# Second layer of a two-layer block: who fetches the expert weights of the overflow blocks

## The chip, the cores and the metric

The kernel runs on one core of a Trainium2 chip. The metric is the time of one execution on the device in microseconds (us), the median of several runs. TensorE is called PE in the rows, VectorE DVE, ScalarE ACT, GpSimd POOL, SyncE SP. "SPq" and "POOLq" are the instruction sequencers of SyncE and GpSimd.

## The reference

1024 tokens (2 batches of 512) of 128 values go through four residual stages. The change touches the second, a mixture of eight experts of which each token uses one:

```python
def _L0_ffn_ref(x, Wg, bg, W1, b1, W2, b2):
    gate_logits = jnp.einsum('btd,de->bte', x, Wg) + bg
    gate_scores = jax.nn.softmax(gate_logits, axis=-1)
    top1_idx = jnp.argmax(gate_scores, axis=-1)
    top1_mask = jax.nn.one_hot(top1_idx, NUM_EXPERTS, dtype=x.dtype)
    top1_weight = jnp.sum(gate_scores * top1_mask, axis=-1, keepdims=True)
    h = jax.nn.silu(jnp.einsum('btd,edh->bteh', x, W1) + b1)
    o = jnp.einsum('bteh,ehd->bted', h, W2) + b2
    y = jnp.sum(o * top1_mask[..., None], axis=2) * top1_weight
    return y
...
x = x + jnp.tanh(g_xattn[0]) * _L0_xattn_ref(_layernorm(x), ctx_768, ...)
x = x + jnp.tanh(g_ffn[0]) * _L0_ffn_ref(_layernorm(x), ...)
x = x + jnp.tanh(g_xattn[1]) * _L1_xattn_ref(_layernorm(x), ctx_768, ...)
x = x + jnp.tanh(g_ffn[1]) * _L1_ffn_ref(_layernorm(x), ...)
```

Model width is 128, hidden width 512. The fourth stage holds attention and a second mixture of 32 experts.

## The kernel before, in words

Every engine has its instructions written out by hand in one program, with semaphores between them; nothing reorders them.

**The first mixture** works on blocks of 128 tokens. VectorE computes for each token a slot in a table in memory (`xs_dram`) of `NB0` = 15 blocks: blocks 0 to 7 belong to experts 0 to 7, and blocks 8 to 14 are overflow blocks, for experts that got more than 128 tokens. Which expert an overflow block belongs to is known only when the routing is done: `ids`, 128 partitions by 8, holds for overflow block m, in column m - 8, the row of the packed weights that each partition needs (first row of the expert plus the partition's number). The step that writes it is the one that brings the semaphore `b_d` to `IDS0`.

GpSimd scatters the tokens to their slots (L710). SyncE loads the 15 blocks into SBUF (L561, in `expert_blocks`). TensorE transposes them (L942) and runs, for each block i, `up(i)` (L957: four products by the first weights), and `down(i)` (L966: four products by the second weights), with ScalarE's SiLU between them (L1397). VectorE adds the bias and writes the block's result (L1730, `YSB[i]`), which raises `b_yo` to i + 1. GpSimd scatters each result block to its tokens' rows of `ys_dram` (L727), which raises `b_sb`. When all fifteen have landed, SyncE loads `ys_dram` back (L565) and VectorE adds it to the residual stream (L1751), from which everything later follows.

**The weights** of one expert are 578 KB, packed 128 partitions by 1156 values. There are `W_RING` = 8 buffers, `pack[0]` to `pack[7]` (parts of the tensors BIG, VBD and PTC). Experts 0 to 7 are loaded ahead, in the setup (L587). Overflow block m takes buffer m - 8 when block m - 8 is through, that is at `b_yo` of m - 7 or more. GpSimd fetches it by an indirect DMA (L724) that reads one row of `ids` per partition, and `up(m)` waits for it (`b_wo[m - 8]`). GpSimd's loop goes over i from 0 to 14: for i up to 6 first the fetch of weights for block i + 8, and then the scatter of block i; from i = 7 on only the scatter.

```python
                    pool.wait_ge(b_xs[i // 4], 16)
                pool.wait_ge(b_yo, i + 1)
                m = i + W_RING
                if E0 <= m < NB0:
                    pool.indirect_dma_start(pack[m % W_RING], None, rows_packed,
```

SyncE, in program order, issues the loads of the blocks (L561), waits for the fifteen scatters, issues the two loads of `ys_dram` (L565), zero fills for the second mixture (L593), and after a wait for VectorE constants of the fourth stage (L603).

Of the kernel before, what the change touches and what calls it, by code (L numbers as in the profile page):

```python
# [13 lines left out]
I32 = mybir.dt.int32  # L14
# [4 lines left out]
P = 128  # L19
# [88 lines left out]
def flamingo_two_layers(nc, t, out):  # L108
# [10 lines left out]
    TPB = SEQ // P  # L119
    NT = NB * TPB  # L120
    T = NB * SEQ
    E0, _, PACK0 = t["L0_ffn_packed"].shape
    F0 = (PACK0 - D) * P // (2 * P + 1)
    C0 = F0 // P
    NB0 = SLOTS0 // P
    W_RING = 8
    E1, _, PACK1 = t["L1_ffn_packed"].shape
    F1x2 = PACK1 - D
    TOPK = 4
# [10 lines left out]
    with ctx:  # L140
        def sb(name, shape, dt=F32):
            return ctx.enter_context(nc.sbuf_tensor(name, list(shape), dt))

        def sem(name):
            return ctx.enter_context(nc.semaphore(name))
# [71 lines left out]
        ids = sb("ids", [P, E0], U32)  # L217
# [50 lines left out]
        pack = [OA_all[:].rearrange("p b h s d -> p (b h s d)")[:, s * PACK0:(s + 1) * PACK0] for s in range(3)]  # L268
# [90 lines left out]
        experts = sb("experts", [P, E1])  # L359
# [26 lines left out]
        s_id = sem("ident_loaded")  # L386
        s_x = [sem(f"x_loaded{b}") for b in range(NB)]
        s_w0 = sem("setup_rows_loaded")
        s_w2 = sem("second_layer_weights_loaded")
        s_w1 = sem("setup_weights_loaded")  # L390
        s_b0 = sem("setup_biases_loaded")
# [28 lines left out]
        s_rl = sem("router_inputs_loaded")  # L420
        b_lg = sem("b_logits")
        b_d = sem("b_router_vector_steps")
# [4 lines left out]
        b_xs = [sem(f"b_blocks_loaded{g}") for g in range((NB0 + 3) // 4)]  # L427
        b_xp = sem("b_blocks_transposed_in_psum")
        b_xe = sem("b_blocks_transposed")
        b_w = [sem(f"b_experts_loaded{s}") for s in range(E0 // 2)]  # L430
        b_wo = [sem(f"b_expert_gathered{s}") for s in range(NB0 - E0)]
        b_up = sem("b_up_products")
        b_si = sem("b_silu")
        b_dn = sem("b_down_products")
        b_yo = sem("b_rows_out")
        b_sb = sem("b_rows_returned")
        b_yl = [sem(f"b_rows_loaded{b}") for b in range(NB)]
# [80 lines left out]
        e_ys = [sem(f"e_rows_stored{s}") for s in range(4)]  # L518
        e_yg = [sem(f"e_rows_gathered{i}") for i in range(TPB)]

        e_w, e_xs, e_yg = b_w[0:4], (b_xs[0:4], b_yl + s_x), (e_yg, b_wo[0:TPB])
        GATHERED0 = (0, 16)
        LOADS0 = 16 * 2
        LOADS1, LOADS = 16, (5, 1, 1, 1)
        LOGITS1 = (bank[2][:, 0:TPB * E1], bank[5][:, 0:TPB * E1])
# [6 lines left out]
        LOGITS0, ONE_HOT0, SLOT0, IDS0, WEIGHT0 = 3, 10, 22, 28, 31  # L532
# [15 lines left out]
        def rows_in(ap):  # L548
            return ap.rearrange("(t p) d -> p t d", p=P)

        def rows_of(b):
            return rows_in(t["x"][b])

        block = ctx.enter_context(nc.Block())


        def expert_blocks(sp):
            sp.wait_ge(b_sc, 16 * NT)
            for g in range(len(b_xs)):
                j0, j1 = 4 * g, min(4 * g + 4, NB0)  # L560
                sp.dma_start(XSB[:, j0:j1, :], xs_dram[j0 * P:j1 * P, :].rearrange("(j p) c -> p j c", p=P))\  # L561
                  .then_inc(b_xs[g], 16)
            sp.wait_ge(b_sb, 16 * NB0)
            for b in range(NB):
                sp.dma_start(YL[:, b * TPB:(b + 1) * TPB, :],  # L565
                             ys_dram[b * SEQ:(b + 1) * SEQ, :].rearrange("(t p) d -> p t d", p=P)).then_inc(b_yl[b], 16)

        @block.sync
        def _(sp):
# [18 lines left out]
            for dst, src in ((head_cols[:], t["c_head_cols"]), (repeat_ctx[:], t["c_repeat_ctx"]),  # L588
                             (own_head[:], t["c_own_head"]), (ob[:], t["L1_xattn_o_b"].partition_broadcast(P))):
                sp.dma_start(dst, src).then_inc(s_cc, 16)  # L590
            expert_blocks(sp)
            for b in range(NB):
                sp.dma_start(xs1_dram[b], t["c_zero_rows"]).then_inc(e_fz, 16)  # L593
# [81 lines left out]
        def _(pool):  # L675
# [21 lines left out]
            def values_by_head(b):  # L697

                for part in range(2):
                    src = (V1TH[:, b * LC:(b + 1) * LC].bitcast(F32), V1TL[:, b * LC:(b + 1) * LC])[part]  # L700
                    pool.tensor_tensor((VTH, VTL)[part][:, b, :].rearrange("p (h k) -> p h k", k=LC),
                                       spread(src, 1, H1), spread(head_cols[:], 2, LC), ALU.mult).then_inc(c_vt, 1)
# [10 lines left out]
            pool.wait_ge(c_vh, 2)  # L713
            values_by_head(0)
            values_by_head(1)
            rows_packed = t["L0_ffn_packed"].rearrange("e p k -> (e p) k")
            pool.wait_ge(b_d, IDS0)
            for i in range(NB0):
                if i % 4 == 0:
                    pool.wait_ge(b_xs[i // 4], 16)  # L720
                pool.wait_ge(b_yo, i + 1)
                m = i + W_RING
                if E0 <= m < NB0:
                    pool.indirect_dma_start(pack[m % W_RING], None, rows_packed,  # L724
                                            bass.IndirectOffsetOnAxis(ap=ids[:, m - E0:m - E0 + 1], axis=0),
                                            bounds_check=E0 * P - 1, oob_is_err=False).then_inc(b_wo[m - E0], 16)
                pool.indirect_dma_start(ys_dram, bass.IndirectOffsetOnAxis(ap=XSB[:, i, P:P + 1].bitcast(U32), axis=0),  # L727
                                        YSB[i], None, bounds_check=T - 1, oob_is_err=False).then_inc(b_sb, 16)
            pool.wait_ge(s_g, 1)
# [59 lines left out]
            for r in range(3 * NG):  # L789
# [29 lines left out]
                if r in (2, 8):  # L819
                    b = r // 6  # L820
# [33 lines left out]
        def _(pe):  # L854
# [90 lines left out]
            def up(i):  # L945
                s = i % W_RING
                if i < E0:
                    pe.wait_ge(b_w[i // 2], 32)
                else:
                    pe.wait_ge(b_wo[i - E0], 16)  # L950
                if i % 4 == 0:
                    pe.wait_ge(b_xe, i // 4 + 1)
                if i >= 3:
                    pe.wait_ge(b_si, i - 2)
                for c in range(C0):
                    cs = slice(c * P, (c + 1) * P)
                    mm = pe.matmul(bank[2 + i % 3][:, cs], w1_of[s][:, cs], XTS[:, i, :], start=True, stop=True)  # L957
                mm.then_inc(b_up, 1)
# [11 lines left out]
            blocks_transposed(0)  # L970
            blocks_transposed(1)
            up(0)
            up(1)
            for i in range(NB0):
                if i in (4, 8):
                    blocks_transposed(i // 4 + 1)
                if i + 2 < NB0:
                    up(i + 2)
                down(i)
# [249 lines left out]
            for q in range(NQ + 2 * TPB):  # L1229
# [31 lines left out]
                m, k = (q - 5) // 4 - 1, (q - 5) % 4  # L1261
# [317 lines left out]
        def _(dve):  # L1579
# [98 lines left out]
            count = bank[7][:, NT * E0:(NT + 1) * E0]  # L1678
# [113 lines left out]
            for u in range(NT):  # L1792
# [5 lines left out]
                b, i = u // TPB, u % TPB  # L1798
# [158 lines left out]
            for q in range(NQ + TPB):  # L1957
                if q < NQ:
                    n, i = q // TPB, q % TPB
# [25 lines left out]
                m, k = q // 4 - 1, q % 4  # L1985
# [62 lines left out]
            def combine1(b):  # L2048
                for i in range(TPB):
                    u = b * TPB + i  # L2050
                    dve.wait_ge(e_yg[b][i], GATHERED0[b] + 16 * TOPK)
                    for k in range(TOPK):
                        dve.wait_ge(s_xu, NT * 4 + TOPK * u + k if k else NT * 3 + u + 1)
                        dve.scalar_tensor_tensor(X[:, u, :], YG[b][i * TOPK + k], wt[:, u, k:k + 1], X[:, u, :],
                                                 ALU.mult, ALU.add).then_inc(s_xu, 1)

            for b in range(NB):
# [9 lines left out]
                for g in range(0 if b else 1, NG1):  # L2067
# [6 lines left out]
                    if g == 5:  # L2074
                        residual(b)
            dve.wait_ge(e_sm, 4)
            combine1(0)
            router1["weights"]()
            dve.wait_ge(e_sm, 8)
            combine1(1)  # L2080


# [28 lines left out]
```

## Time and profile before

| what | value |
|---|---|
| median of 3 runs | 478.01 us (476.27 to 479.18) |
| the profiled execution's own time | 480.53 us |
| its span in the trace | 478.7 us |
| granted TensorE clock over the span, mean | 0.864 of full |
| PE busy | 357.8 us, 75% of the span |
| DVE busy | 299.7 us, 63% |
| ACT busy | 212.9 us, 44% |
| POOL busy | 209.5 us, 44% |
| DMA | 50.62 MB, mean 106 GB/s |

Times of the trace count from the span's start. Between the span and the execution's time lie 1.83 us outside the trace. The first mixture's blocks lie between about 50 and 95 us. The "chain" is the work that ended last, followed back from the last instruction; a stretch that isn't on it can become longer by its slack at no cost.

### The profile page before, as it was taken

The page shows a single profiled execution, that of the slowest core. Times are in us where ns is not written, and L with a number is a line of the kernel's source. Part 1 is how long each engine was busy: PE and PEld are TensorE (multiplying, and loading weights), DVE is VectorE, ACT ScalarE, POOL GpSimd, SP SyncE. Part 2 cuts the span into 40 slices and gives each one's busy share as a digit, 9 for nine tenths or more (in the row PEclk, how much of TensorE's full clock was granted, in tenths as well). Part 3 has the DMA queues.
Part 4 walks back from the last instruction along what each step waited for, and adds up shares of the span by engine and source line. Part 5 has one row for each costly group of instructions (what it writes and reads, how often), then busy time and mean ns, then how long its engine had stood idle before and what let it go on. Part 6 is the DMA issues. An engine that isn't in the chain of part 4 may idle for free.

```text
span 478.7 us, 8280 instructions
## 1 busy us (share of the span) xinstructions
PE 357.8 (75%) x2689; PEld 312.1 (65%) x2689; DVE 299.7 (63%) x972; ACT 212.9 (44%) x593; POOL 209.5 (44%) x216
## 2 busy tenths in 40 slices
PE   2940598668989756898988999697997995899200
PEld 2840498537988646798878989697994664466100
DVE  4462121549857599979977897899845653134522
ACT  2210164024534215648674867665764452254200
POOL 4025867460000347636544463624761470660372
PEclk9965599959979877889998999986898999699855
DMA  3971356484000022332537127120715137131321
GB/s 98 343 246 34 96 170 211 140 290 129 0 1 1 0 61 62 78 73 51 154 78 226 45 63 188 31 58 2 230 51 177 51 117 267 47 95 70 101 60 33
DMA packets 30434, 50.62 MB, mean 106 GB/s; under 512 B 6756, under 2 KB 19423, under 8 KB 30313
## 3 DMA queue, kind: packets, MB, share of 16 engines
q1 hardware_dynamic: 23668, 36.09, 25.6%
q0 software_dynamic: 3888, 9.59, 6.6%
q10 hardware_dynamic: 2837, 4.42, 2.5%
q8 instruction: 22, 0.36, 0.3%
q14 instruction: 19, 0.16, 0.1%
HBM read 33.81 MB, written 13.55 MB: 99 GB/s over the span
## 4 chain that ended last, share of the span: by engine, by line
PE 50%; DVE 19%; issue 11%; POOL 8%; DMA 6%; ACT 3%; SPq 1%; POOLq 0%; ACTq 0%; DVEq 0%
PE top L1150 7%; PE mid L1289 6%; PE top L1309 3%; PE bank L1033 3%; PE mid L1123 2%; PE top L1198 2%; PE mid L1124 2%; PE bank L1137 2%; PE mid L957 2%; PE bank L1217 2%; PE top L1298 2%; PE top L966 2%; POOL W2L L841 1%; DVE BIG L1826 1%; PE bank L1189 1%
## 5 line engine op out<-in xcount | busy, mean ns | idle before, releaser
L797 POOL TENSOR_TENSOR BIG<-BIG 128x512 f32<-128x512 f32 x21 | 26.8, 1274 | 40.5 <-DVE BIG L1826 38.4
L832 POOL DMA_INDIRECT xs_dram<-XR,slot x32 | 32.2, 1007 | 20.8 <-DVE slot L1933 10.8
L1289 PE MATMUL mid<-BIG,VBD 128*64 (+1 forms) x256 | 36.1, 429 | 3.4 <-ACT VBD L1491 3.0
L1518 ACT ACTIVATE XNS<-XNS,nm 128x256 f32<-128x256 f32 x64 | 32.1, 506 | 11.0 <-DVE nm L1971 10.9
L1518 ACT ACTIVATE YT<-YT,nm 128x128 f32<-128x128 f32 (+1 forms) x64 | 28.6, 449 | 17.8 <-DVE nm L1971 17.8
L1124 PE MATMUL mid<-HL,HH 128*128 128x256 f32 (+1 forms) x128 | 36.1, 302 | 0.0
L688 POOL TENSOR_SCALAR ve<-mv 128x4 f32<-128x4 f32 x8 | 1.8, 230 | 77.1 <-DVE mv L1589 77.1
L802 POOL TENSOR_TENSOR W2H<-BIG,HH 128x512 fp32r<-128x512 f32 x16 | 20.4, 1275 | 31.6 <-ACT HH L1454 31.6
L1150 PE MATMUL top<-BIG,PTC 128*128 128x64 f32 x224 | 31.0, 282 | 3.8 <-ACT PTC L1502 3.6
L1150 PEld LDWEIGHTS top<-BIG,PTC 128*128 128x128 f32 x224 | 29.4, 203 | 5.8 <-ACT PTC L1502 5.4
L1150 PE MATMUL top<-VBD,PTC 128*128 128x64 f32 x224 | 30.9, 282 | 1.1 <-ACT PTC L1502 1.0
L1150 PEld LDWEIGHTS top<-VBD,PTC 128*128 128x128 f32 x224 | 29.6, 204 | 1.9 <-ACT PTC L1502 1.9
L1966 DVE CUSTOM_DVE_ANT_0 XNS<-mid,own_head 128x256 f32<-128x256 f32 x64 | 24.4, 418 | 9.3 <-PE mid L1124 9.2
L1289 PEld LDWEIGHTS mid<-BIG,VBD 128*64 128x64 f32 x256 | 18.9, 153 | 15.7 <-issue 10.2
L2039 DVE TENSOR_TENSOR PTC<-mid,PTC 128x256 f32<-128x256 f32 x32 | 13.3, 422 | 25.1 <-ACT PTC L1542 24.6
L811 POOL TENSOR_TENSOR HL<-BIG,W2L 64x512 fp32r<-64x512 f32 x16 | 22.4, 1403 | 13.9 <-ACT W2L L1458 13.4
L1123 PE MATMUL mid<-W2L,VTH 128*128 128x256 f32 (+1 forms) x64 | 21.0, 347 | 9.2 <-POOL HL L811 4.4
L1124 PEld LDWEIGHTS mid<-HL,HH 128*128 128x128 f32 x128 | 27.2, 212 | 0.1
L1971 DVE SCALAR_TENSOR_TENSOR nm<-mD,nsink 128x2 f32<-128x2 f32 x64 | 24.5, 383 | 2.2
L1542 ACT ACTIVATE PTC<-mid 128x256 f32<-128x256 f32 x32 | 12.3, 384 | 30.1 <-PE mid L1289 30.1
L1502 ACT COPY PTC<-bank 128x512 f32<-128x512 f32 x32 | 18.7, 583 | 14.5 <-PE bank L1137 14.4
L1826 DVE SCALAR_TENSOR_TENSOR BIG<-BIG,qkv_bias,own_head 128x512 f32<-128x512 f32 x24 | 23.2, 967 | 0.0
(358 smaller groups left out, 1068.9 us busy)
## 6 DMA issues: line engine op xcount, KB each, us to landing
ys_dram<-W ACTq DMA_DIRECT2D x16, 256.0 KB, 2.1
BIG<-in_L_ffn_packed_dram SPq DMA_DIRECT2D x5, 578.0 KB, 9.3
VTH<-HH SPq DMA_DIRECT2D x16, 128.0 KB, 2.3
VTH<-W2H SPq DMA_DIRECT2D x16, 128.0 KB, 2.4
VTL<-HH SPq DMA_DIRECT2D x16, 128.0 KB, 2.3
VTL<-W2H SPq DMA_DIRECT2D x16, 128.0 KB, 2.4
BIG<-in_L_ffn_packed_dram SPq DMA_DIRECT2D x5, 384.0 KB, 4.1
BIG<-in_L_ffn_packed_dram SPq DMA_DIRECT2D x1, 1728.0 KB, 8.0
```

Of the source, the lines that this page charges most:

```text
L797: pool.tensor_tensor(TS[:, r % 2], T1[:, r % 2], T2[:, r % 2], ALU.add).then_inc(d_ts, 1)
L802: pool.tensor_tensor(QL[:, n % 2], TS[:, r % 2], QH[:, n % 4].bitcast(F32), ALU.subtract)\
L811: ins = pool.tensor_tensor(KL[q][rows_, n % 2], TS[rows_, r % 2], KHH[rows_, n % 2].bitcast(F32), ALU.subtract)
L832: pool.indirect_dma_start(xs1_dram[b], bass.IndirectOffsetOnAxis(ap=slot1[:, u, k:k + 1], axis=0), XR[:, u, :], None, bounds_check=SLOTS1 ...
L1123: pe.matmul(o, UQ[n % 4][:, hd, tk], KHH[:, G % 2, keys], start=True, stop=False)
L1124: mm = pe.matmul(o, QH[:, n % 4, tk], KL[hd][:, G % 2, keys], start=False, stop=True)
L1150: mm = pe.matmul(o, PT[:, q % 2, (2 * hd + kb) * P:(2 * hd + kb + 1) * P], VS[b][:, i - 1 + kb, g * DH:(g + 1) * DH], start=(kb == 0 or i ...
L1289: mm = pe.matmul(bank[2 + n % 3][h * HALF:(h + 1) * HALF, j * F1x2:(j + 1) * F1x2], XST[G % 3][:, x0:x0 + HALF], up_weights(p, h), start=T ...
L1518: ins = act.activation(pr, pr, ACT.Exp, bias=nm[:, n % 2, i, hd:hd + 1], scale=DH ** -0.5, accum_out=lD[:, n % 2, i, hd:hd + 1])
L1826: dve.scalar_tensor_tensor(T2[:, r % 2], T2[:, r % 2], qkv_bias[:, col + 1:col + 2], sinT, ALU.add, ALU.mult).then_inc(d_t, 1)
L1966: ins = dve.tensor_tensor_reduce(SM[q % 4][:, at], bank[2 + q % 2][:, at], window[:, k0:256], 1.0, -3e38, ALU.add, ALU.max, mD[:, q % 4, h ...
L1971: dve.scalar_tensor_tensor(nm[:, n % 2, i, :], mD[:, q % 4, :], -DH ** -0.5, nsink[:, 2 * c:2 * c + 2], ALU.mult, ALU.min).then_inc(d_nm, 1)
```

## The change

The seven fetches of weights for the overflow blocks move from GpSimd to SyncE. SyncE waits until `ids` is written, reads the first partition's seven row numbers into registers, and then issues for each block an ordinary DMA of 128 consecutive rows from that register's row, after the same condition on `b_yo` as before. GpSimd's loop keeps its scatters and loses its wait for `ids`. The semaphores of the fetches become two new ones and five of the setup that are no longer in use, with the counts that these already hold; the last gathers of the second mixture (`e_yg`) get semaphores of their own in place of shared ones.

```diff
-        b_wo = [sem(f"b_expert_gathered{s}") for s in range(NB0 - E0)]
+        b_wo = list(zip((sem("b_first_overflow"), sem("b_next_overflow"), s_id, s_w0, s_w1, s_b0, s_rl),
+                        (0, 0, 16, 96, 64, 96, 64)))
...
-        e_w, e_xs, e_yg = b_w[0:4], (b_xs[0:4], b_yl + s_x), (e_yg, b_wo[0:TPB])
-        GATHERED0 = (0, 16)
+        e_w, e_xs, e_yg = b_w[0:4], (b_xs[0:4], b_yl + s_x), (e_yg, [sem(f"e_last_rows_gathered{i}") for i in range(TPB)])
...
+            sp.wait_ge(b_d, IDS0)
+            rows0 = nc.values_load_multi_w_load_instructions(ids[0:1, 0:NB0 - E0].bitcast(I32), engines=(mybir.EngineType.SP,),
+                                                             min_val=0, max_val=(E0 - 1) * P,
+                                                             skip_runtime_bounds_check_because=IN_EXPERTS)[1]
+            rows_packed = t["L0_ffn_packed"].rearrange("e p k -> (e p) k")
+            for m in range(E0, NB0):
+                sp.wait_ge(b_yo, m - W_RING + 1)
+                sp.dma_start(pack[m % W_RING], rows_packed[bass.ds(rows0[m - E0], P), :]).then_inc(b_wo[m - E0][0], 16)
             sp.wait_ge(b_sb, 16 * NB0)
...
-            rows_packed = t["L0_ffn_packed"].rearrange("e p k -> (e p) k")
-            pool.wait_ge(b_d, IDS0)
             for i in range(NB0):
                 if i % 4 == 0:
                     pool.wait_ge(b_xs[i // 4], 16)
                 pool.wait_ge(b_yo, i + 1)
-                m = i + W_RING
-                if E0 <= m < NB0:
-                    pool.indirect_dma_start(pack[m % W_RING], None, rows_packed,
-                                            bass.IndirectOffsetOnAxis(ap=ids[:, m - E0:m - E0 + 1], axis=0),
-                                            bounds_check=E0 * P - 1, oob_is_err=False).then_inc(b_wo[m - E0], 16)
                 pool.indirect_dma_start(ys_dram, bass.IndirectOffsetOnAxis(ap=XSB[:, i, P:P + 1].bitcast(U32), axis=0),
                                         YSB[i], None, bounds_check=T - 1, oob_is_err=False).then_inc(b_sb, 16)
...
-                    pe.wait_ge(b_wo[i - E0], 16)
+                    pe.wait_ge(b_wo[i - E0][0], b_wo[i - E0][1] + 16)
...
-                    dve.wait_ge(e_yg[b][i], GATHERED0[b] + 16 * TOPK)
+                    dve.wait_ge(e_yg[b][i], 16 * TOPK)
```

On GpSimd, in the loop over result blocks: before, the last three fetches (into BIG, VBD and VBD) stand between scatters to `ys_dram`. `b_rows_out` is the semaphore `b_yo`, `b_blocks_loaded` is `b_xs`.

```order
L724 DMA BIG<-in_L_ffn_packed_dram,ids 128x1156 [waits b_rows_out,b_blocks_loaded1]
L727 DMA ys_dram<-W,BIG 1024x128
L724 DMA VBD<-in_L_ffn_packed_dram,ids 128x1156 [waits b_rows_out]
L727 DMA ys_dram<-W,BIG 1024x128
L724 DMA VBD<-in_L_ffn_packed_dram,ids 128x1156 [waits b_rows_out]
L727 DMA ys_dram<-W,BIG 1024x128
L727 DMA ys_dram<-W,BIG 1024x128 [waits b_rows_out]
```

The same loop now, from the tokens' values by head (L711) on:

```order
L711 TENSOR_TENSOR VTL<-V1TL,head_cols 128x1232
L730 DMA ys_dram<-W,BIG 1024x128 [waits b_rows_out,b_blocks_loaded0]
L730 DMA ys_dram<-W,BIG 1024x128 [waits b_rows_out] x3
L730 DMA ys_dram<-W,BIG 1024x128 [waits b_rows_out,b_blocks_loaded1]
L730 DMA ys_dram<-W,BIG 1024x128 [waits b_rows_out] x3
```

All fetches are gone from it, and each scatter carries its own wait for its block's result.

On SyncE, between the loads of the blocks and the loads of `ys_dram`, before:

```order
L561 DMA BIG<-xs_dram 128x4x132 [waits b_tokens_dispatched]
L561 DMA BIG<-xs_dram 128x4x132 x2
L561 DMA BIG<-xs_dram 128x3x132
L565 DMA X<-ys_dram 128x4x128 [waits b_rows_returned]
L565 DMA X<-ys_dram 128x4x128
```

and now (`b_router_vector_steps` is `b_d`; five pairs of an ISA instruction with the wait and a DMA into BIG stand in a row, of which the last is shown):

```order
L563 DMA BIG<-xs_dram 128x3x132
L566 TENSOR_LOAD ids [waits b_router_vector_steps]
L572 ISA [waits b_rows_out]
L572 DMA BIG<-in_L_ffn_packed_dram 128x1156
L572 ISA [waits b_rows_out]
L572 DMA VBD<-in_L_ffn_packed_dram 128x1156
L572 ISA [waits b_rows_out]
L572 DMA VBD<-in_L_ffn_packed_dram 128x1156
L575 DMA X<-ys_dram 128x4x128 [waits b_rows_returned]
```

SyncE gets the register load and seven fetches, all ahead of its wait for the fifteen scatters.

## Rows read from the trace of the kernel before

**Rows 1.** The page: the chain that ended last, shares by engine

```profile
PE 50%; DVE 19%; issue 11%; POOL 8%; DMA 6%; ACT 3%; SPq 1%; POOLq 0%; ACTq 0%; DVEq 0%
```

**Rows 2.** The chain, 62 to 101 us: start us, us, what

```profile
62.33 0.89 PE mid L957 x8
63.22 0.89 PE top L966 x8
...
75.04 5.64 DMA VBD<-in_L_ffn_packed_dram,ids
...
83.67 2.69 PE top L966 x24
...
86.39 0.30 DVE W L1730
...
87.95 0.97 POOL ys_dram L727
...
89.23 2.10 DMA ys_dram<-W,BIG
...
91.35 2.80 DMA X<-ys_dram
...
94.17 1.14 DVE X L1751 x4
...
100.66 2.09 PE bank L999 x2
```

**Rows 3.** GpSimd's fetches (L724) and scatters (L727): min/median/max ns, first and last start

```profile
L724 POOL DMA_INDIRECT BIG<-in_L_ffn_packed_dram,ids x5: 1032/1035/1078, 61.8 to 72.4; - x5
DMA to landing us min/median/max: 4.5/5.0/5.6
L727 POOL DMA_INDIRECT ys_dram<-W,BIG x15: 966/978/1013, 63.2 to 89.2; - x15
```

**Rows 4.** Timeline: start us, us, engine line operation, [idle before, releaser]

```profile
60.58 0.29 DVE L1730 TENSOR_TENSOR W<-top,BIG 128x128 f32<-128x128 f32 x1 [4.16 <-PE top L966]
61.81 1.08 POOL L724 DMA_INDIRECT BIG<-in_L_ffn_packed_dram,ids  x1 [3.67 <-DVE W L1730]
69.64 0.97 PEld L957 LDWEIGHTS mid<-BIG 128*128 128x128 f32 x8
77.67 0.97 PEld L957 LDWEIGHTS mid<-BIG 128*128 128x128 f32 x8 [0.48 <-DMA BIG<-in_L_ffn_packed_dram,ids]
80.72 0.97 PEld L957 LDWEIGHTS mid<-BIG,VBD 128*128 128x128 f32 x8 [1.19 <-DMA VBD<-in_L_ffn_packed_dram,ids]
91.01 1.03 DVE L1741 TENSOR_TENSOR VBD<-bank,own_head 128x512 f32<-128x512 f32 x2 [0.20 <-PE bank L985]
98.83 1.15 PE L887 MATMUL bank<-ident,XN 128*128 128x128 f32 x4 [7.26 <-DVE XN L1595]
```

**Rows 5.** SyncE's waits; the writer of `ids`; TensorE's idle time at a register load

```profile
SPq L565 <- DMA ys_dram<-W,BIG: 38.6, 1, 38.6
L1709 DVE TENSOR_SCALAR ids<-ends,XNS x1: 230/230/230, 39.4 to 39.4; 128x8 uint32<-128x8 f32 x1
405.79 0.81 PE L1217 MATMUL bank<-ident,HH 128*128 128x128 f32 x4 [2.98 <-issue]
```

**Rows 6.** SyncE's transfers of weights: count, KB each, us to landing

```profile
BIG<-in_L_ffn_packed_dram SPq DMA_DIRECT2D x5, 384.0 KB, 4.1
BIG<-in_L_ffn_packed_dram SPq DMA_DIRECT2D x1, 960.0 KB, 5.2
PTC<-in_L_ffn_packed_dram SPq DMA_DIRECT2D x1, 578.0 KB, 15.5
```

**Rows 7.** Windows: stretch, busy of PE, PEld, DVE, ACT, POOL, PEclk, DMA share, GB/s

```profile
20.00:30.00 10.00, 4.46 (x30) 3.51 (x28) 8.67 (x40) 1.96 (x4) 2.51 (x4) 0.86 1.04 382
95.00:96.00 1.00, 0.00 (x0) 0.00 (x0) 1.00 (x6) 0.00 (x0) 0.00 (x0) 0.75 1.50 524
109.00:110.00 1.00, 0.52 (x3) 0.27 (x2) 0.97 (x3) 0.24 (x1) 0.00 (x0) 0.93 1.03 343
```

More of the change, by code:

```diff
@@ L552, in rows_of @@
             return rows_in(t["x"][b])
+        IN_EXPERTS = "VectorE counts 0 or more experts and takes min(count, E0 - 1) * P"
         block = ctx.enter_context(nc.Block())
```

## The prediction

> **What bounds the kernel now.** I read the page's chain first: half of it is TensorE and 8% GpSimd [rows 1], so GpSimd's work is on the path somewhere. Then the chain in order of time around the first mixture [rows 2]. TensorE alternates `up` and `down`, 0.89 us each, a period of 1.78 us per block. Where the overflow blocks begin, the chain leaves TensorE and goes through GpSimd's queue and a DMA of weights (75.04, 5.64 us); at the end it goes from VectorE's last result, ready at 86.39 + 0.30 = 86.69, to GpSimd, whose last scatter starts only at 89.23, to the scatter's landing (2.10), the load of the returned rows (2.80) and VectorE's residual add at 94.17. The reader is to see two losses with one cause. GpSimd issues 7 fetches and 15 scatters in a row, and it is late. The first loss is on TensorE: in the timeline it waits for weights ahead of `up(12)` and `up(13)`, 0.48 and 1.19 us of idle weight loading [rows 4]. Since a group of weight loads shows 0.97 us but the next one starts 0.89 after it, each wait costs 0.08 more: 0.56 + 1.27 = 1.83 us. The second loss is GpSimd's backlog: 89.23 - 86.69 = 2.54 us from the last result to the issue of its scatter.
>
> **GpSimd's part.** Removed: 7 fetches of 1.03 us [rows 3] and a gap of 0.30 us each (scatters follow each other every 89.23 - 87.95 = 1.28 us for 0.97 us of work [rows 2]). That is 7 x 1.33 = 9.3 us of GpSimd, but it comes out mostly as idle time; on the path lies only what follows. The fifteen scatters remain, each after its own result. How soon a scatter starts after a result for which GpSimd waits, one row shows: the first result is ready at 60.58 + 0.29 = 60.87 and the first fetch's DMA instruction starts at 61.81 [rows 4], 0.94 us after. I take 0.94; below it lies 0 (a sequencer that has prepared the scatter beforehand), which I keep for the range.
>
> **TensorE's part.** With weights in time the 1.83 us of waits go. `up(8)` starts at 69.64 with buffer 0 free at 60.87: a fetch has 8.77 us until it stalls anything. For the last, block 14, the buffer is free with the seventh result, about 72.0 (60.87, six periods of 1.78, and my estimate of 0.4 for the block transposes between), and `up(14)` would start a period behind `up(13)`, at 80.72 + 1.78 - 1.83 = 80.67: 8.6 us.
>
> **SyncE's part.** Added: one register load of seven numbers and seven DMA issues. SyncE sits idle for the 38.6 us up to its load of the returned rows at 91.35 [rows 2, 5], from 52.7 on, so this lies in idle time; queued behind it are only those loads of `ys_dram`, the zero fills and constants, and the last fetch is issued at about 72, long before the scatters are through. `ids` is written at 39.4 us. The price of the register load isn't in SyncE's rows; the nearest is TensorE's, where 31 such numbers go with 2.98 us of idle time [rows 5], some 0.1 us each. Seven come to 0.7 us, at most 3 us, in the 8.2 us between 52.7 and 60.87. It is hidden by 5 us or more.
>
> How long SyncE's fetch takes to land has no row in this stage, so I bound it. From below: SyncE's later transfers of 384 KB take 4.1 us and of 960 KB 5.2 us [rows 6], between which 578 KB comes to about 4.5 us. From above: the last 578 KB of the setup's weights take 15.5 us [rows 6], but there eight are issued in 7 us with other loads ahead of them, while the DMA engines are full at 382 GB/s [rows 7]. Here one is issued per 1.78 us: 592 KB plus a scatter of 66 KB are 369 GB/s, just under that rate. I take 5 us, as GpSimd's fetches took here too, 4.5 to 5.6 us [rows 3]. At 5 us there are 3.6 us to spare, and a slip by backlog of, say, 0.5 us per transfer would give 3 us at the seventh, still in time.
>
> A rule speaks against a gain from such a move. The fetch is no faster by any row above; what changes is who issues it and when. The Trainium skill ("DMA: Bandwidth & Descriptors", section "Issuing engines are not separate DMA queues") says that DMAs of all engines run on the same 16 DMA engines and that another issuing engine saves only the issue time, which is usually small beside the transfer. By that alone the sum would be nothing, 478.0 us. The trace agrees on the first half (a fetch by GpSimd lands in about 5 us, and one by SyncE would in about 4.5), but 1.33 us of issue, seven times, on an engine that is 2.54 us late is what this sum is made of.
>
> **The sum.** In the profiled execution, results 12, 13 and 14 come 0.90 us apart, since three `down` groups run together (2.69 us for 24 records [rows 2]). Result 12 is ready at 86.69 - 1.79 = 84.90 before, and at 84.90 - 1.83 = 83.07 after. Up to it results come every 1.78 us, which is more than GpSimd's 1.28, so no backlog stands: scatter 12 starts at 83.07 + 0.94 = 84.01, and the next two follow at GpSimd's own pace, 1.28 each, the last at 86.57. Before it was 89.23: 2.66 us earlier. The landing and the load behind it stay, 2.10 and 2.80. VectorE must not be late instead: it is busy until 92.04 with values for the next stage, behind TensorE (91.01 + 1.03 [rows 4]), and these move by 1.83 to 90.2, while the loaded rows come at 94.17 - 2.66 = 91.5. So all 2.66 us reach L1751, and from there the kernel hangs on the residual stream. The bounds: with no delay ahead of a waiting scatter the last starts at 85.63, 3.6 us gained. If TensorE's waits stayed and only the backlog went, it would start at 84.90 + 0.94 + 2.56 = 88.40, 0.8 us gained.
>
> The profiled execution took 480.53 us, of which 1.83 lie outside the span, and would take 477.9. It was 2.5 us over the median of its runs, which I hold to be scatter between executions (the runs span 2.9 us); applied to the median the change gives 478.01 - 2.66 = **475.3 us**.
>
> **Rivals.** *The gain is given back later.* Every later stage starts earlier by the same amount, but nothing ties a later stage to absolute time except TensorE's clock, and the kernel meets falls of it at many places (mean 0.864). For it: runs of one kernel differ by 2.9 us, as much as the gain. Against: the DMAs behind the stage (zero fills, constants) are issued by SyncE after the same events as before. It gives 478.0 us.
>
> *The clock helps too.* TensorE is idle for 7.26 us up to 98.83 [rows 4], the clock falls from 2.4 to 1.2 GHz within the window 95 to 96 and is back in the window 109 to 110 [rows 7]. The idle stretch becomes 0.8 us shorter (2.66 - 1.83). Were the fall left out or the return earlier, the products of the queries (2.09 us [rows 2], twice) and what stands around them would run at up to twice the pace, 2.7 us at most: 475.3 - 2.7 = 472.6 us. Against: the fall comes some 4 us into a stretch that stays 6.4 us long.
>
> *SyncE's fetches land late and TensorE waits more.* If a fetch takes L us, `up(8)` waits L - 8.8, and through result 6, which stands behind `up(8)`, `up(14)` waits about L - 8.6 again: 2L - 17.4 in all. Against 1.83 us of waits before and 0.8 us that GpSimd gains in any case, it decides from a sum of 2.66, L = 10.0 us; at L = 12.4 the kernel is 1% slower; at the 15.5 us of the setup's last transfer [rows 6] the waits are 13.6 us, GpSimd's end moves by 13.6 - 2.66 = 10.9, and the time is 488.9 us. For it: at 369 GB/s asked the DMA engines would be nearly full, and a backlog adds up. Against: seven transfers even at 2.4 us each, and 4.5 for the first, are through at 60.87 + 4.5 + 14.4 = 79.8, before 80.67.
>
> *The change does not take effect*: SyncE is held ahead of its fetches. It would have to be held from 52 to beyond 61 us by a register load, and no row goes above 3 us; it falls under the late fetches.
>
> **How the numbers follow.** The forecast gets 0.77, with a range of its own of 473.6 to 477.1 (0.8 to 3.6 us gained, and 0.8 us of scatter of a median on the fast side). The gain given back 0.10, at 478.0. The clock 0.08, at 472.6. Late fetches 0.05, up to 488.9. 1% is 4.8 us, about what a measurement of this kernel can tell from no change: faster than 473.2 are the clock and a part of the forecast's fast end, 0.14; slower than 482.8 the larger part of the late fetches and some scatter, 0.06; the rest, 0.80, is within. The range for 8 in 10 is 472.6 to 478.2: it takes in the forecast, the bounds and the greater part of the gain given back.
>
> **What would show it.** Right: no idle time of TensorE ahead of L960 in overflow blocks; SyncE's seven fetches issued at the results, the first near 61 and the last near 72 us, landing in about 5 us; the last scatter about 86.6 us, 1.7 us behind the last result rather than 2.5; L1751's successor near 91.5. Wrong: landings over 8.8 us with idle time ahead of `up(8)`; a scatter that starts 2 us or more after its result; or a stage that ends early by 2.7 us and a total that does not move.

## The result and the profile after

| what | before | after |
|---|---|---|
| median of 12 runs, taken together | 476.27 us (474.96 to 480.00) | 475.24 us (468.55 to 480.73) |
| ratio, 95% interval | | 0.9887 (0.9845 to 0.9930) |
| mean of all 12 | 476.88 us | 474.96 us |
| the profiled execution, its span | 480.53, 478.7 us | 479.46, 477.7 us |
| granted TensorE clock of that execution, mean | 0.864 | 0.868 |

By the ratio the change brings 1.1%: 478.01 x 0.9887 = 472.6 us, 5.4 us less, where 2.66 were forecast. The forecast is below the interval, which begins at 0.70% (3.3 us): right in sign, wrong in size. The ratio leaves out executions more than 1.5% above the fastest of their kernel; here these are six of the twelve after (the other six have a mean of 471.51) and none of before. Over all executions the difference is 1.9 us with a standard error of 1.3. Why these two figures stand apart is taken up below.

The chain after, around the stage (start us, us, what):

```profile
80.90 0.89 PE mid L960 x8
81.80 2.69 PE top L969 x24
...
84.51 0.30 DVE W L1733
...
86.45 2.09 DMA ys_dram<-W,BIG
...
88.56 2.61 DMA X<-ys_dram
...
91.20 1.14 DVE X L1754 x4
...
97.69 2.09 PE bank L1002 x2
```

The DMA of weights has gone from the chain: TensorE runs on to 81.80 + 2.69 = 84.49 without a wait for weights. The last result is ready at 84.51 + 0.30 = 84.81, the last scatter starts at 86.45 (it was 89.23), and the residual add at 91.20 (it was 94.17) [rows 2]. From the last result to its scatter it is 1.64 us instead of 2.54.

SyncE's and GpSimd's own rows (operation, count: min/median/max ns, first and last start):

```profile
L566 SPq TENSOR_LOAD <-ids x1: 1147/1147/1147, 52.7 to 52.7; - x1
```

```profile
L572 SPq FUSED_REGOPS  x7: 37/37/51, 60.8 to 72.0; - x7
...
L572 SPq DMA_DIRECT2D BIG<-in_L_ffn_packed_dram x5: 332/333/370, 61.0 to 68.6; - x5
...
L572 SPq DMA_DIRECT2D VBD<-in_L_ffn_packed_dram x2: 333/333/333, 70.3 to 72.1; - x2
...
DMA to landing us min/median/max: 3.8/5.2/5.6
```

```profile
L730 POOL DMA_INDIRECT ys_dram<-W,BIG x15: 964/969/1018, 61.7 to 86.5; - x15
...
  DVE W L1733: 12.3, 12
```

These answer to [rows 3]. The seven fetches are issued from 61.0 to 72.1 and land in 5.2 us against 5.0 by GpSimd: no faster. GpSimd, which ran without a pause, now waits: the profile puts a wait for VectorE ahead of 12 of its 15 scatters (one of them, at 85.13, is only the usual gap of 0.30 us).

The timeline at the stage's two ends and at the next stage's start:

```profile
60.52 0.29 DVE L1733 TENSOR_TENSOR W<-top,BIG 128x128 f32<-128x128 f32 x1 [4.14 <-PE top L969]
61.66 1.01 POOL L730 DMA_INDIRECT ys_dram<-W,BIG  x1 [3.45 <-DVE W L1733]
...
82.73 0.29 DVE L1733 TENSOR_TENSOR W<-top,BIG 128x128 f32<-128x128 f32 x1 [1.50 <-PE top L969]
...
83.85 0.97 POOL L730 DMA_INDIRECT ys_dram<-W,BIG  x1 [0.88 <-DVE W L1733]
...
89.14 1.03 DVE L1744 TENSOR_TENSOR VBD<-bank,own_head 128x512 f32<-128x512 f32 x2 [0.20 <-PE bank L988]
...
95.86 1.15 PE L890 MATMUL bank<-ident,XN 128*128 128x128 f32 x4 [6.16 <-DVE XN L1598]
```

They answer to [rows 4]. A waiting scatter starts 61.66 - 60.81 = 0.85 us and 83.85 - 83.02 = 0.83 us after its result; the ninth, at 77.08, takes 1.21 us, still short of the 2 us that the prediction named as a sign of being wrong. VectorE's values for the next stage are ready at 90.17, before the returned rows at 91.17. TensorE's idle stretch is 6.16 instead of 7.26 us, and it starts again 2.97 us earlier.

The clock after the stage (columns as in [rows 7]):

```profile
91.00:92.00 1.00, 0.00 (x0) 0.00 (x0) 0.80 (x4) 0.00 (x0) 0.00 (x0) 0.97 2.89 1072
105.00:106.00 1.00, 1.00 (x6) 0.92 (x4) 1.00 (x2) 1.00 (x1) 0.00 (x0) 0.70 0.93 304
```

The fall comes within this TensorE pause and ends within 105 to 106, where before it lay between the windows at 95 and 109 [rows 7]. It moved with the stage; the products of the queries still take 2.09 us, at 1.2 GHz.

### The profile page after: what moved, and what is told of

Its sections match the earlier page's. It is cut to its first block, busy times and chain, and to the rows that moved or that the text cites. A ratio compares the mean times of both kernels' runs of the same rounds, so it can differ in the third digit from the quotient of the medians.

```text
span 477.7 us, 8290 instructions
## 1 busy us (share of the span) xinstructions
PE 354.3 (74%) x2689; PEld 309.5 (65%) x2689; DVE 298.8 (63%) x972; ACT 212.9 (45%) x593; POOL 202.1 (42%) x209
## 4 chain that ended last, share of the span: by engine, by line
PE 47%; DVE 22%; issue 10%; POOL 8%; DMA 6%; ACT 4%; SPq 2%; POOLq 0%; ACTq 0%; DVEq 0%
PE mid L1292 6%; PE top L1153 6%; PE top L1312 3%; PE bank L1036 3%; PE mid L960 3%; PE top L969 3%; DMA W<-in_qkv_w_groups_dram 2%; PE top L1201 2%; DVE BIG L1829 2%; PE bank L1220 2%; PE top L1301 2%; DVE BIG L1825 2%; PE mid L1126 2%; PE bank L1140 1%; POOL W2L L844 1%
## 5 line engine op out<-in xcount | busy, mean ns | idle before, releaser
L1153 PE MATMUL top<-BIG,PTC 128*128 128x64 f32 x224 | 32.0, 287 | 6.3 <-ACT PTC L1505 6.2
L1153 PEld LDWEIGHTS top<-BIG,PTC 128*128 128x128 f32 x224 | 30.4, 209 | 7.9 <-ACT PTC L1505 7.5
L1974 DVE SCALAR_TENSOR_TENSOR nm<-mD,nsink 128x2 f32<-128x2 f32 x64 | 22.7, 355 | 2.2
L1969 DVE CUSTOM_DVE_ANT_0 YT<-mid,own_head 128x128 f32<-128x128 f32 (+1 forms) x64 | 20.1, 350 | 5.2 <-PE mid L1127 5.2
```

The source lines that it names most:

```text
L1153: mm = pe.matmul(o, PT[:, q % 2, (2 * hd + kb) * P:(2 * hd + kb + 1) * P], VS[b][:, i - 1 + kb, g * DH:(g + 1) * DH], start=(kb == 0 or i ...
L1969: ins = dve.tensor_tensor_reduce(SM[q % 4][:, at], bank[2 + q % 2][:, at], window[:, k0:256], 1.0, -3e38, ALU.add, ALU.max, mD[:, q % 4, h ...
L1974: dve.scalar_tensor_tensor(nm[:, n % 2, i, :], mD[:, q % 4, :], -DH ** -0.5, nsink[:, 2 * c:2 * c + 2], ALU.mult, ALU.min).then_inc(d_nm, 1)
```

## Where the time goes further on

If each later step came earlier by the same amount, the whole would be 2.97 us shorter in the trace. The two spans differ by 1.0. Two steps of TensorE behind the stage show it (min/median/max ns, first and last start): the third stage's output products, after (L1054) and before (L1051), and transposes of tokens for the fourth stage, after (L1162) and before (L1159):

```profile
L1054 PE MATMUL bank<-WT,OT x16: 270/275/276, 137.0 to 165.0; 128*128 128x128 f32 x16
```

```profile
L1051 PE MATMUL bank<-WT,OT x16: 270/275/415, 142.9 to 171.7; 128*128 128x128 f32 x16
```

```profile
L1162 PE MATMUL bank<-ident,X x8: 272/357/421, 301.6 to 363.2; 128*128 128x128 f32 x8
```

```profile
L1159 PE MATMUL bank<-ident,X x8: 271/272/299, 302.3 to 363.4; 128*128 128x128 f32 x8
```

The changed kernel leads by 2.97 us at the transposes of 95.86, by 5.9 at 137.0, by 0.7 at 301.6 and by 0.2 at 363.2. Nothing in the change touches these steps. One thing that differs is the clock, before (first fence) and after (second):

```profile
136.00:140.00 4.00, 3.96 (x27) 3.87 (x28) 0.00 (x0) 1.55 (x3) 0.00 (x0) 0.56 0.00 0
258.00:266.00 8.00, 6.79 (x44) 6.59 (x45) 5.43 (x15) 4.55 (x14) 5.12 (x4) 0.79 0.54 196
```

```profile
133.00:137.00 4.00, 3.92 (x35) 3.75 (x36) 0.82 (x3) 2.71 (x5) 0.00 (x0) 1.00 0.00 0
258.00:266.00 8.00, 5.77 (x28) 5.77 (x28) 2.81 (x10) 4.67 (x14) 3.50 (x3) 0.57 0.24 58
```

The profiled execution of before has a fall at 136 to 140 (0.56) that the one of after doesn't have (1.00). Across it the lead grows from 2.97 us to 5.9, so one such fall is worth as much as the change. In the window 258 to 266 both have a fall, after's the longer (0.57 against 0.79).

The second thing is a wait for a load in the fourth stage. ScalarE casts attention weights that SyncE has loaded (192 KB), and behind that, in its own order, copies a block that TensorE needs; before (first fence) and after (second):

```profile
262.90 0.51 ACT L1424 CAST W1H<-W 128x384 fp32r<-128x384 f32 x1 [3.02 <-DMA W<-in_qkv_w_groups_dram]
```

```profile
259.18 0.51 ACT L1427 CAST W1H<-W 128x384 fp32r<-128x384 f32 x1 [4.33 <-DMA W<-in_qkv_w_groups_dram]
...
260.23 1.97 PE L1153 MATMUL top<-BIG,PTC 128*128 128x64 f32 x8 [2.95 <-ACT PTC L1505]
```

After, TensorE waits 2.95 us for that copy, and the load is on the chain; before, TensorE has no such wait. The lead is 5.04 us ahead of this place and 1.52 us behind it (VectorE's steps at 251.57 and 271.92 of before's trace). The load itself is hardly slower (7.4 against 7.0 us to landing). The second trace of the changed kernel has the wait too, 1.39 us, and its lead over before's goes from 6.04 to 3.58 us there. How much of these losses is the wait and how much the clock no run takes apart.

## The experiments

Two theories. *Local*: the stage ends 2.66 us earlier and the whole follows one for one; the rest of the measured difference is scatter of executions with the clock. Rival, *clock*: an earlier or shorter pause changes where the clock falls, and the kernel gains more than the stage does. Within the stage there are two more: TensorE's waits set its end, or GpSimd's queue does. All differences of means below are against the kernel before of the same session (29 executions for the first four, mean 476.39; 35 for the last four, mean 476.54), with the standard error. "First result" is VectorE's first result of the first mixture being ready (60.87 before), which takes out shifts of earlier stages.

### The same kernel again

The code is unchanged.

> The changed kernel once more, unedited, for a second trace and more executions. The first trace shows the first mixture's stage ending 2.9 us earlier, as the prediction had it (2.66), but a total that is hardly shorter, while the twelve executions together are 1.1% shorter in ratio. Theory of the shift: the change is worth the stage's 2.7 to 3.0 us and nothing more, ratio 0.994, and what a single execution has beyond it comes from where the TensorE clock falls later on, as often a loss as a gain. Theory of the clock: the earlier stage puts the later stages in places where the clock falls less, ratio 0.989 or below again, with a mean granted clock higher than before's. The second trace's stage should again end 2.7 to 3.0 us before that of the kernel before.

Median 471.56 us of 6 (468.47 to 477.60), ratio 0.9881 (0.9830 to 0.9933). From the first result to the last scatter's start: 86.57 - 60.93 = 25.64 us, as after (86.45 - 60.81), against 28.36 before. The ratio came a second time, so it isn't one session's accident. The mean of all 6 is 4.7 us below before's, with an error of 1.4; pooled with the first 12 the difference is 2.8 with an error of 1.0. The expectation gave the theory of the clock a sign, a mean granted clock higher than before's. It isn't there: the mean over these 6 is 0.8745 and over the 29 of before in the same session 0.8741; over the first 12 of the changed kernel it is 0.8701.

### SyncE fetches, GpSimd stays as busy

GpSimd keeps seven gathers, of 64 KB each into a buffer that is free then, so its queue is as before while TensorE's weights come by SyncE.

```diff
             for i in range(NB0):
...
                 pool.wait_ge(b_yo, i + 1)
+                if i < NB0 - E0:
+                    pool.indirect_dma_start(YT[:, i * D:(i + 1) * D], None, t["x"].rearrange("b t d -> (b t) d"),
+                                            bass.IndirectOffsetOnAxis(ap=ids[:, i:i + 1], axis=0),
+                                            bounds_check=E0 * P - 1, oob_is_err=False).then_inc(b_dm, 16)
```

> SyncE fetches the weights as in the changed kernel, but GpSimd still issues seven indirect gathers in the places of the old fetches, of 64 KB each from the input into a tensor that is free at the time; ScalarE waits for them before it overwrites that tensor. TensorE's waits for weights stay away, GpSimd's issue time comes back. If the stage's end hangs on GpSimd's queue alone, the last scatter starts near 89.2 us as before, the whole gain is lost and the ratio is 1.00, although TensorE has no wait. If TensorE's 1.83 us of waits were on the path, as my sum had it, about 1.8 us of the gain stay, ratio 0.996.

Median 475.44 us of 12, ratio 0.9999 (0.9968 to 1.0031). The first result, the scatters, and the end of the chain:

```profile
60.02 0.29 DVE L1740 TENSOR_TENSOR W<-top,BIG 128x128 f32<-128x128 f32 x1 [4.06 <-PE top L975]
```

```profile
L736 POOL DMA_INDIRECT ys_dram<-W,BIG x15: 971/974/1008, 62.6 to 88.7; - x15
```

```profile
88.68 2.07 DMA ys_dram<-W,BIG
```

TensorE has no wait for weights here, and still the last scatter starts 88.68 - 60.31 = 28.37 us after the first result: before's 28.36. So GpSimd's 22 issues in a row, from the first to the last, set the stage's end alone. The first theory of the expectation holds; by the second 1.8 us of the gain would have stayed. TensorE's 1.83 us of waits lay under them. The move of the fetch itself, seen as a transfer, is worth nothing; the issue time on GpSimd is worth all.

### SyncE's fetches three blocks later

```diff
-                sp.wait_ge(b_yo, m - W_RING + 1)
+                sp.wait_ge(b_yo, m - W_RING + 4)
```

> The changed kernel with SyncE's fetches issued three results later, about 5.4 us. A fetch lands about 5.2 us after its issue and has 8.8 us to spare from its result on, so TensorE should wait about 1.8 us ahead of the ninth block, and about as much once more later in the stage, 3 to 4 us in all. GpSimd has no backlog. The last scatter then starts at 86.5 + 3.6 = 90 us, the ratio is about 1.00 to 1.005: it shows what late fetches cost one for one, and that the plain transfers take 5 us also when TensorE waits for them. Rival: the transfers go faster when fewer scatters stand beside them, under 4 us, and the stage loses less than 1.5 us.

Median 478.33 us of 12, ratio 1.0036 (0.9995 to 1.0078). TensorE's weight loading waits in five of the seven blocks (the idle time stands in brackets):

```profile
68.83 0.97 PEld L960 LDWEIGHTS mid<-BIG 128*128 128x128 f32 x8 [0.49 <-DMA BIG<-in_L_ffn_packed_dram]
...
71.81 0.97 PEld L960 LDWEIGHTS mid<-BIG 128*128 128x128 f32 x8 [1.11 <-DMA BIG<-in_L_ffn_packed_dram]
...
74.39 0.97 PEld L960 LDWEIGHTS mid<-BIG 128*128 128x128 f32 x8 [0.43 <-DMA BIG<-in_L_ffn_packed_dram]
...
79.17 0.97 PEld L960 LDWEIGHTS mid<-BIG 128*128 128x128 f32 x8 [1.13 <-DMA BIG<-in_L_ffn_packed_dram]
...
81.97 0.97 PEld L960 LDWEIGHTS mid<-BIG,VBD 128*128 128x128 f32 x8 [0.94 <-DMA VBD<-in_L_ffn_packed_dram]
```

```profile
89.72 2.10 DMA ys_dram<-W,BIG
```

The waits are 4.10 us, 4.50 with 0.08 for each. The last scatter starts 89.72 - 59.49 = 30.23 us after the first result, 4.59 later than in the changed kernel: once GpSimd has no backlog, TensorE's waits count one for one. The mean rose by 1.8 +- 0.8 us over before; the stage's end by 30.23 - 28.36 = 1.87.

### The stage's end put back by small loads

The gain of the stage is given back by a wait that touches neither GpSimd nor the weights: SyncE loads 4 KB and waits for it ahead of the loads of `ys_dram`. The second kernel does it four times (shown).

```diff
...
+            for i in range(4):
+                sp.dma_start(late[:], t["L0_ffn_Wg"]).then_inc(s_late, 16)
+                sp.wait_ge(s_late, 16 * (i + 1))
             sp.wait_ge(b_sb, 16 * NB0)
```

> The changed kernel with one small load (4 KB) issued and waited for by SyncE ahead of its load of the returned rows, which puts 2 to 2.5 us between the last scatter and the residual add. Theory of the shift: the total is 2 to 2.5 us longer than the changed kernel's in ratio, 0.998 to the kernel before, since a delay at this place costs what it lasts. Theory of the clock: later stages are back near their old places, and the ratio goes back to 1.00 or beyond, a loss of 4 us or more for a delay of 2.5.

> The changed kernel with four small loads, each waited for, ahead of the load of the returned rows. One such load put 1.65 us into the chain in the trace of the shorter delay, so four put 6.6. Theory of the shift: the mean over the executions is 6.6 us above the changed kernel's, about 480.5, ratio to before near 1.008. Theory of the clock (later places matter): the slope is not one; by the ratios so far 1.65 us cost 4.5, so either four cost far more than 6.6 or, back in a good place, less than 5.

Once: median 475.62 us of 12, ratio 0.9975 (0.9938 to 1.0012). Four times: 479.90 us of 12, ratio 1.0054 (1.0013 to 1.0095). The chains:

```profile
87.88 1.63 DMA late<-in_L_ffn_Wg_dram
...
89.53 2.84 DMA X<-ys_dram
```

```profile
88.49 1.73 DMA late<-in_L_ffn_Wg_dram
...
93.35 1.54 DMA late<-in_L_ffn_Wg_dram
...
94.91 2.73 DMA X<-ys_dram
```

The small loads stand between the landing of the last scatter and the load of the returned rows. The delays are 1.65 (2 to 2.5 were expected) and 94.91 - 88.49 = 6.42 us (6.6). With the stage's 2.72 us gained, that is -1.07 and +3.70 us; the means moved by -0.9 +- 1.0 and +3.6 +- 0.9. So these two places of the stage's end cost what the stage says; an effect of where the clock falls, on top of it, would show as a departure from that, and within the error of 1 us there is none. Neither run stands at the changed kernel's own place, so they don't rule such an effect out there.

### TensorE kept busy up to the next stage

Identity products into unused banks stand ahead of the third stage's transposes: 50 behind the change, 60 in the kernel before.

```diff
+            for i in range(50):
+                pe.matmul(bank[2 + i % 2][:, 0:P], ident[:], ident[:], start=True, stop=True)
             pe.wait_ge(c_vb, NB + 6)
```

> The changed kernel with 50 more products of the identity by itself (128x128, thrown away) ahead of TensorE's wait for the returned tokens, in a stretch of 6 us in which it is idle after the first mixture. The granted clock should then not fall to 1.2 GHz before the next stage begins, or fall later. If it holds, the products of the queries (2.09 us each) take 1.0 us and the next stage starts its scores up to 2.7 us earlier, ratio to the changed kernel 0.994; this is the price of my rival of the clock. If the clock falls all the same once the sparse work of the next stage begins, the gain is under 0.5 us.

> The kernel before with 60 such products in the same place, where TensorE is idle for 7 us. If the change's gain has nothing to do with the clock after the stage, this kernel stands to the one with 50 products in the changed kernel as before to after: it is 2.7 to 3 us longer, and its own ratio to the kernel before is that of the fill alone, 0.994 if the clock holds. If the gain came in part from that stretch of low clock, the two filled kernels are closer together than 2 us.

Behind the change: median 475.08 us of 12, ratio 1.0002 (0.9967 to 1.0036). In the kernel before: 480.01 of 12, ratio 1.0058 (1.0016 to 1.0101). The chain and a window with the fill behind the change:

```profile
88.50 11.17 PE mid L999 x100
99.66 0.45 PE bank L890 x4
...
100.78 1.14 PE bank L1004 x2
```

```profile
100.00:101.00 1.00, 0.33 (x2) 0.23 (x2) 0.00 (x0) 0.59 (x1) 0.94 (x2) 1.00 0.00 0
```

and the fill in the kernel before:

```profile
91.14 13.40 PE mid L996 x120
```

The fill is too long, so neither kernel came near the ratio of 0.994 that was expected: each product is two records of 0.11 us, and 50 of them take 11.17 us, where TensorE had some 6 us free. So the fill and not the returned rows sets when the transposes start. The clock holds (1.00), and the products of the queries take 1.14 instead of 2.09 us. What that is worth is read at VectorE's first centring of the third stage, after, with 50 products, and before with 60:

```profile
106.28 0.64 DVE L1775 TENSOR_TENSOR BIG<-mid,mC 128x462 f32<-128x462 f32 x1
```

```profile
107.47 0.64 DVE L1777 TENSOR_TENSOR BIG<-mid,mC 128x462 f32<-128x462 f32 x1
```

```profile
112.35 0.64 DVE L1774 TENSOR_TENSOR BIG<-mid,mC 128x462 f32<-128x462 f32 x1
```

Counted from the first result (60.81, 59.61, 60.43) these are 45.47, 47.86 and 51.92 us. The transposes start 39.89 us after the first result with the fill and 35.05 without: 4.84 late; the centring is 2.39 late. So a held clock gives back 4.84 - 2.39 = 2.45 us in this stretch. The two filled kernels are 51.92 - 47.86 = 4.06 us apart, not the 2.7 to 3 or under 2 of the expectation: the ten products more are 10 x 0.223 = 2.23 us, and the fill starts 1.82 us later in the kernel before (91.14 - 60.43 against 88.50 - 59.61), with TensorE's waits. So this pair doesn't tell the theories of the clock apart. A fill that ends in time (some 26 products) wasn't tried.

### Only two fetches moved

In the kernel before, blocks 13 and 14 get their weights by SyncE, the other five by GpSimd.

```diff
...
+            for m in range(NB0 - 2, NB0):
+                sp.wait_ge(b_yo, m - W_RING + 1)
+                sp.dma_start(pack[m % W_RING], rows_packed[bass.ds(rows0[m - E0], P), :]).then_inc(b_wo[m - E0], 16)
...
-                if E0 <= m < NB0:
+                if E0 <= m < NB0 - 2:
```

> The kernel before with only the last two fetches (blocks 13 and 14) moved to SyncE; the five others stay on GpSimd. If the change's worth is GpSimd's backlog at the end, taking two issues of 1.33 us out of its row is nearly enough: the queue ends 2.66 us earlier by itself, at 86.57, but result 12 still comes after one wait of TensorE (0.56 us), so the last scatter starts at 83.63 + 0.94 + 2.56 = 87.1 us, 2.1 us before that of the kernel before. Rival: all seven issues count, and two of seven give 0.8 us.

Median 477.30 us of 12, ratio 0.9987 (0.9942 to 1.0033). TensorE's weight loads, the landing of GpSimd's five fetches, and the chain's end:

```profile
76.20 0.97 PEld L967 LDWEIGHTS mid<-BIG 128*128 128x128 f32 x8 [1.30 <-DMA BIG<-in_L_ffn_packed_dram,ids]
...
79.50 0.97 PEld L967 LDWEIGHTS mid<-BIG 128*128 128x128 f32 x8 [1.44 <-DMA BIG<-in_L_ffn_packed_dram,ids]
```

```profile
71.91 7.55 DMA BIG<-in_L_ffn_packed_dram,ids
...
86.95 0.30 DVE W L1740
...
88.89 2.10 DMA ys_dram<-W,BIG
```

The backlog is gone (88.89 - 87.25 = 1.64 us), but TensorE waits 2.74 us, for GpSimd's own fetches, which take up to 7.5 us where they took 5.6 at most [rows 3]. The last scatter starts 28.53 us after the first result: nothing gained. The expectation, a last scatter near 87.1 (26.2 us after the first result), missed, and so did its rival of 0.8 us gained: the expectation counted on a single wait of TensorE, of 0.56 us. GpSimd's fetches for blocks 11 and 12, for which TensorE waits, are issued at 69.28 and 71.91, no later than before counted from the first result, and SyncE's for blocks 13 and 14, which are needed last, at 69.9 and 71.7. So data for later blocks shared the DMA engines with those for earlier ones; that this is why GpSimd's landed late is my reading of the times, and no run took it apart.

### The nine kernels together

| kernel | first result to first centring, us | against before's 48.38 | mean, all executions, against before |
|---|---|---|---|
| after | 45.47 | -2.91 | -1.9 +- 1.3 (n 12) |
| the same again | 45.64 | -2.74 | -4.7 +- 1.4 (n 6) |
| GpSimd stays busy | 48.31 | -0.07 | -0.6 +- 0.9 |
| fetches late | 50.24 | +1.86 | +1.8 +- 0.8 |
| one small load | 47.36 | -1.02 | -0.9 +- 1.0 |
| four small loads | 52.02 | +3.64 | +3.6 +- 0.9 |
| fill, behind the change | 47.86 | -0.52 | -1.7 +- 0.8 |
| fill, before | 51.92 | +3.54 | +3.5 +- 0.9 |
| two fetches moved | 48.46 | +0.08 | +0.4 +- 1.2 |

The third column is one profiled execution; the fourth is worked out over all executions. Every row agrees within one and a half errors, five of the nine within half of one: what reaches the centring reaches the end, one for one, over a range of 6.5 us. The two rows of the unchanged code, pooled, give -2.8 +- 1.0 against -2.8. By this line the change is worth 0.6%.

The two ratios of 0.9887 and 0.9881 say more, 5.4 and 5.7 us. The ratios of the seven edited kernels stay within 1.1 us of the second column, so only the changed kernel as it is departs, twice. It has the lowest executions of all, 468.47 and 468.55, against 471.15 for the best of the others, and these are real. The mean granted clock doesn't explain them: the two have 0.879 and 0.882, and the 15 executions of before with 0.879 to 0.883 take 473.0 to 477.3 us. Whether the changed kernel meets something fortunate more often than the others (where the clock falls, or how a wait such as the one at 260 turns out), and so gains some 2.5 us beyond the stage, or 18 executions fell well, no run here decides. What would decide is many more executions of both kernels side by side, with traces of the lowest ones; the changed kernel's two traces are of executions of 479.46 and 477.60 us.

## Why the prediction was wrong in its size

- **What bounds the stage**: the two losses are there as read, but not side by side. The kernel in which GpSimd stays busy shows that its queue alone set the end (28.37 against 28.36 us); TensorE's waits were its consequence and lay under it. The prediction's formula had this in it (the last scatter goes from the last result, whichever is later), and its sum came out right. Its bound of 0.8 us ("If TensorE's waits stayed and only the backlog went") supposes the waits apart from GpSimd's queue. With two fetches moved the backlog went, but the waits grew from 1.83 to 2.74 + 0.16 = 2.90 us. The bound's own sum, 88.40 - 60.87 = 27.53 us from the first result, with 1.07 us more of waits is 28.60; measured are 28.53. So the sum holds and its condition didn't. With the fetches late it is 27.53 - 1.83 + 4.50 = 30.20, measured 30.23.
- **GpSimd's part**: a waiting scatter starts 0.83 to 0.85 us after its result, forecast 0.94; the last scatter at 86.45, forecast 86.57. From the first result the gain is 2.72 us, forecast 2.66.
- **TensorE's part**: as forecast, no wait ahead of L960; the chain has `up(14)` at 80.90, and its weight load started at 80.63, forecast 80.67.
- **SyncE's part**: the register load took 1.147 us, forecast 0.7 (too little by 0.4) and at most 3, hidden by 60.81 - 53.85 = 7 us. The landing is 5.2 us at the median and 5.6 at most, forecast 5 with 3.6 us to spare.
- **A page's rule** (the Trainium skill, "DMA: Bandwidth & Descriptors", section "Issuing engines are not separate DMA queues": another issuing engine saves only the time to initiate a DMA). The trace agrees on the transfer, 5.2 against 5.0 us; that the issue time is small beside the transfer is true here too (1.28 to 1.33 against 5), but it stood 22 times in a row in one queue, and this queue was the stage's bound.
- **VectorE and the residual stream**: the add at 91.20, forecast 91.5; VectorE's other work is done at 90.17, forecast 90.2. Of the 0.3 us more, 0.19 is the load of the returned rows (2.61 against 2.80), which differs so between executions: 2.61 to 2.84 in these kernels.
- **The step that failed** is the last of the sum, "from there the kernel hangs on the residual stream", by which 2.66 us were taken to the end with 0.8 us of scatter. The time measured is 5.4 us less (3.3 to 7.4), so a term of 2.7 us (0.7 to 4.7) is missing that this step held to be zero. The rival of the clock had such a term, at most 2.7 us in the stretch from 95 to 109, with a chance of 0.08, and its time of 472.6 us is the measured one. That is chance: in both traces of the changed kernel the fall there stayed, as argued against it. The size of its term was right: the clock held by hand gave 2.45 us. The clock's other falls, of which the profile had many (mean 0.864), were named only under the gain given back, and the wait for the attention weights at 260 not at all. One fall more or less in the third stage moved the lead by as much as the whole change (2.97 to 5.9 us), that wait came with a loss of 2.5 to 3.5 us, and a range of 0.8 us for scatter of a median was too narrow beside them. Where the missing 2.7 us come from stays open: over all executions the two sets of the changed kernel give 2.8 +- 1.0 us, which is the stage's gain with no such term, and only the ratios have it.

## What to carry to other kernels

Where one engine issues a row of DMAs without a pause, count its issues between the first event it waits for and the last one it releases, and hold that against the engines it feeds: moving issues to an idle engine gains the difference even when the transfers are no faster, but look at when the data of the others then land: moving only the last two gained nothing here. An engine's waits that are caused by a queue are not to be added to that queue's lateness; here they went with it, and counted one for one only once it was gone. And when a gain is below what one fall of the clock costs, take the stage's gain from the trace and the total from the means of many executions. Here a median, a ratio and a mean of the same 12 executions gave 1.0, 5.4 and 1.9 us for a gain of 2.7 us in the stage. When two traces drift apart behind a change, look at the waits as well as at the clock before giving either as the cause.

## What the runs showed of the hardware

- A register load of seven numbers from SBUF takes SyncE 1.147 us; a DMA with its row in a register then costs 0.40 us (0.037 + 0.029 of register work, 0.333 of issue), against 1.03 us and a gap of 0.30 for an indirect one on GpSimd.
- A transfer of 578 KB in 128 rows by SyncE and one by an indirect DMA of GpSimd land in the same time, 5.2 and 5.0 us, but with both under way GpSimd's took up to 7.55 us.
- A product of two f32 identities of 128 by 128 stands in the trace as two records, 0.223 us together at the full clock.
- Executions of one kernel on one core differ by more than this change is worth: 468.55 to 480.73 us for the changed kernel, 472.00 to 484.69 for the one before over 35. The mean granted clock tells only a part of it: at 0.877 the kernel before took from 474.77 to 479.74 us.
